# Four more dense source sets in a graph layer, with their counts built by halves of the source blocks

**Trace summary.** How to read it: one execution, slowest core, us unless ns; L and a number is a source line. 1 busy time by engine, 2 the same in 40 slices (tenths; PEclk the granted TensorE clock), 3 DMA queues, 4 the chain that set the end, 5 groups by cost and what they waited for, 6 DMA issues and landing times.

```text
span 1783.2 us, 35081 instructions
## 1 busy us (share of the span) xinstructions
PE 1569.7 (88%) x11607; PEld 1216.7 (68%) x11607; DVE 1116.1 (63%) x4250; ACT 792.6 (44%) x2024; POOL 1235.8 (69%) x1268
## 2 busy tenths in 40 slices
PE   1298999889996599999999999999999999999998
PEld 1155566567775377777777777777777777777777
DVE  8743333245541377777777777777777767777775
ACT  4744444333441144444444444444444444444443
POOL 1277777777777777777777777777777777777500
PEclk9999999999997699999999999999999999999999
DMA  6666666655558434444443444444344444434300
GB/s 216 212 180 186 186 189 189 182 176 154 151 157 252 139 116 123 123 123 125 123 124 116 123 125 122 124 123 119 118 124 123 124 124 122 124 114 124 100 19 9
DMA packets 142607, 245.42 MB, mean 138 GB/s; under 512 B 27342, under 2 KB 95358, under 8 KB 142430
## 3 DMA queue, kind: packets, MB, share of 16 engines
q0 software_dynamic: 60240, 164.58, 32.0%
q1 hardware_dynamic: 82190, 78.59, 13.5%
HBM read 210.97 MB, written 32.09 MB: 136 GB/s over the span
## 4 chain that ended last, share of the span: by engine, by line
POOL 43%; PE 26%; issue 15%; DVE 9%; DMA 3%; ACT 2%; POOLq 0%; SPq 0%; DVEq 0%
POOL sb_ring L675 43%; PE ps_expert L968 4%; PE ps_hidden L957 4%; PE ps_hidden L850 3%; PE ps_zone L788 3%; PE ps_zone L790 3%; DMA sb_ring<-xn_table,sb_idx 2%; PE ps_proj L895 2%; PE ps_zone L735 1%; ACT sb_adjacency L1071 1%; PE ps_turned L749 1%; DVE sb_stats L1260 1%; PE ps_turned L743 1%; PE ps_proj L922 1%; DVE sb_arena L1329 1%
## 5 line engine op out<-in xcount | busy, mean ns | idle before, releaser
L675 POOL DMA_INDIRECT sb_ring<-xn_table,sb_idx x1255 | 1227.8, 978 | 443.0 <-issue 434.5
L957 PE MATMUL ps_hidden<-sb_arena 128*128 128x128 f32 x3136 | 430.7, 281 | 0.0
L957 PEld LDWEIGHTS ps_hidden<-sb_arena 128*128 128x128 f32 x3136 | 396.5, 192 | 45.7 <-issue 29.9
L968 PE MATMUL ps_expert<-sb_arena,sb_stage 128*128 128x256 f32 x1568 | 411.0, 385 | 2.7 <-DVE sb_arena L1677 2.1
L1146 ACT ACTIVATE sb_stage<-ps_hidden,sb_b_col 128x128 f32<-128x128 f32 x784 | 244.5, 363 | 340.0 <-PE ps_hidden L957 338.8
L968 PEld LDWEIGHTS ps_expert<-sb_arena,sb_stage 128*128 128x128 f32 x1568 | 268.8, 191 | 26.6 <-issue 5.3
L1677 DVE SCALAR_TENSOR_TENSOR sb_arena<-ps_expert,sb_small,sb_arena 128x256 f32<-128x256 f32 x392 | 188.8, 482 | 74.3 <-PE ps_expert L968 58.1
L788 PE MATMUL ps_zone<-sb_arena,sb_adjacency 128*121 128x256 f16 x686 | 158.5, 275 | 2.2 <-ACT sb_adjacency L1071 2.1
L790 PE MATMUL ps_zone<-sb_arena,sb_adjacency 128*121 128x257 f16 x686 | 158.2, 275 | 0.0
L735 PE MATMUL ps_zone<-sb_ring,sb_onehot 128*32 128x256 f16 (+1 forms) x2126 | 95.8, 280 | 33.5 <-DMA sb_ring<-xn_table,sb_idx 32.8
L735 PEld LDWEIGHTS ps_zone<-sb_ring,sb_onehot 128*32 128x32 f16 x2126 | 40.6, 95 | 90.5 <-issue 85.0
(11 more groups left out here) (185 smaller groups left out, 2164.5 us busy)
## 6 DMA issues: line engine op xcount, KB each, us to landing
sb_ring<-xn_table,sb_idx POOLq DMA_INDIRECT x1255, 2.8
keys_values<-sb_stage SPq DMA_DIRECT2D x49, 256.0 KB, 2.5
sb_stage<-keys_values SPq DMA_DIRECT2D x96, 128.0 KB, 2.9
sb_sums<-x SPq DMA_DIRECT2D x7, 896.0 KB, 10.0
sb_stage<-x SPq DMA_DIRECT2D x49, 128.0 KB
xn_transposed<-sb_stage SPq DMA_DIRECT2D x49, 128.0 KB
sb_arena<-xn_transposed SPq DMA_DIRECT2D x49, 128.0 KB
sb_arena<-x SPq DMA_DIRECT2D x49, 128.0 KB, 3.1
```

The costliest lines, as they stand in the source:

```text
L675: pool.indirect_dma_start(ring3[:, place, 0:2 * D], None, table, bass.IndirectOffsetOnAxis(tile_idx, 0)).then_inc(signal, 16)
L957: mm = pe.matmul(hidden[e % 2][:, j * P:(j + 1) * P], w1_sb[:, e, c, j * P:(j + 1) * P], halves(tokens_t[b % 2])[:, c, :], start=c == 0, s ...
L968: mm = pe.matmul(expert[e % 2][:, 0:D], halves(act_h[e % len(act_h)])[:, c, :], w2_sb[:, e, c, :], start=c == 0, stop=c == KC - 1, skip_gr ...
```

**Old kernel.**

| | before |
|---|---|
| time, median of 3 | 1785.22 us (1783.87 to 1786.93) |
| the profiled execution | 1785.23 us, span 1783.2 us, granted TensorE clock 0.978 |
| PE busy | 1569.7 us, 88% |
| PE weight loads | 1216.7 us, 68% |
| POOL busy | 1235.8 us, 69% (gathers: 1227.8 us) |
| DVE busy | 1116.1 us, 63% |
| ACT busy | 792.6 us, 44% |
| chain that ended last | POOL 43%, PE 26%, issue 15%, DVE 9%, DMA 3%, ACT 2% |

**Task.**

```python
xn = _layernorm(x)
neigh_sum = segment_sum(xn[src], dst, num_segments=6250)      # 200000 edges
deg = segment_sum(ones_like(dst), dst, num_segments=6250)
h = concat([xn, neigh_sum / maximum(deg, 1)]); g = normalize(relu(h @ W + b))
x = x + g + linear_attention(xn)          # softmax of k over nodes, of q over 32 features
x = x + moe(_layernorm(x))                # 8 experts, top 2, 256 -> 256 -> 256, all computed
```

**Change tried.** There are 18 dense sets for 14, so 396 tiles are dense and 1167 are gathered. The counts of a set are built for one half of the source blocks (24 or 25 of 49) at a time: all 11 groups of the first half, then all of the second. After the first three groups of a half, each further group stands between chunks of three blocks (six matmuls) of products of the half before it; three banks of PSUM hold groups as before. The one-hot matrices are made for each half, in batches of three groups: the key compare covers only the half's columns, and the low compare is made twice, once for each half. A unit of b1 gets 4.6 tiles for 4.4 and 3.3 of dense budget for 2.5, one of b2 3.6 for 3.4 and 3.85 for 3.1, a build (now of one half) costs 0.23 in that plan, and an expert step gets 2.06 tiles for 2.4. A few scratch arrays of the start move, with one more wait on VectorE there.

```diff
-SETS = 14
+SETS = 18
...
-DOH_RING = 8
-DOH_BATCH = 4
-MULT_CHUNK = 7
+BUILD_LEAD = 3
+MULT_CHUNK = 3
+BATCH_GROUPS = 3
+BATCH_TILES = BATCH_GROUPS * GROUP_TILES
+HALF_BATCHES = -(-SET_GROUPS // BATCH_GROUPS)
+DOH_RING = 2 * BATCH_TILES
...
-B1_TILES, B2_TILES = 4.4, 3.4
-B1_DENSE, B2_DENSE = 2.5, 3.1
-BUILD_COST, HI_COST, FINISH_COST = 0.46, 0.23, 0.6
+B1_TILES, B2_TILES = 4.6, 3.6
+B1_DENSE, B2_DENSE = 3.3, 3.85
+BUILD_COST, HI_COST, FINISH_COST = 0.23, 0.23, 0.6
 HEAD0_TILES = (4, 4, 8)
-MAIN_RATE, MAIN_CHUNK = 2.4, 8
+MAIN_RATE, MAIN_CHUNK = 2.06, 8
...
+def chunks_of(half):
+
+    hi = HALF_HI[half]
+    stops = [*range(hi.start + MULT_CHUNK, hi.stop - MULT_CHUNK + 1, MULT_CHUNK), hi.stop]
+    return [range(a, b) for a, b in zip([hi.start] + stops, stops)]
+
+
 def dense_pieces():
 
+
     pieces = []
-    for s in range(SETS):
-        for g in range(SET_GROUPS):
-            pieces.append((BUILD_COST, Build(s, g)))
-            if g == 2 and s:
-                pieces.append((FINISH_COST, Finish(s - 1)))
-        for h in range(0, BLOCKS, MULT_CHUNK):
-            pieces.append((HI_COST * MULT_CHUNK, Mult(s, range(h, h + MULT_CHUNK))))
-    return pieces + [(FINISH_COST, Finish(SETS - 1))]
+    for s, half in itertools.product(range(SETS + 1), (0, 1)):
+        builds = [(BUILD_COST, Build(s, half, g)) for g in range(SET_GROUPS)] if s < SETS else []
+        of = s if half else s - 1
+        mults = [(HI_COST * len(c), Mult(of, c)) for c in chunks_of(1 - half)] if 0 <= of < SETS else []
+        pieces += builds[:BUILD_LEAD]
+        if half and s:
+            pieces.append((FINISH_COST, Finish(s - 1)))
+        for m, b in itertools.zip_longest(mults, builds[BUILD_LEAD:]):
+            pieces += [p for p in (m, b) if p]
+    return pieces
+
+
+def builds_through(batch):
+
+    half, n = divmod(batch, HALF_BATCHES)
+    return half * SET_GROUPS + min((n + 1) * BATCH_GROUPS, SET_GROUPS)
...
+            def build_group(p):
+                half = p.set * 2 + p.half
+                q = half * SET_GROUPS + p.group
+                batch, first = half * HALF_BATCHES + p.group // BATCH_GROUPS, p.group % BATCH_GROUPS * GROUP_TILES
+                pe.wait_ge(dense_onehots, batch + 1)
+                wait(pe, half_evicted, q - BUILD_BUFS + 1)
+                keys = HALF_KEYS[p.half].stop - HALF_KEYS[p.half].start
+                for n in range(GROUP_TILES):
+                    place = batch % 2 * BATCH_TILES + first + n
+                    mm = pe.matmul(build[q % BUILD_BUFS][:, 0:keys], lo_onehot3[:, place, :],
+                                   key_onehot3[:, place, 0:keys], start=n == 0, stop=n == GROUP_TILES - 1,
+                                   skip_group_check=True)
+                mm.then_inc(half_built, 1)
 
             def multiply(s, chunk):
-                first_half = chunk.stop <= HALF_HI[0].stop
-                pe.wait_ge(half_evicted, (s + 1) * SET_GROUPS * 2 - first_half)
+                half = chunk.start >= HALF_HI[1].start
+                pe.wait_ge(half_evicted, (s * 2 + half + 1) * SET_GROUPS)
                 wait(pe, set_copied, s)
...
-                        for h in (0, 1):
-                            q = (p.set * SET_GROUPS + p.group) * 2 + h
-                            act.wait_ge(half_built, q + 1)
-                            to = adj3[:, HALF_HI[h].start:HALF_HI[h].stop,
-                                      p.group * GROUP_SPAN:(p.group + 1) * GROUP_SPAN]
-                            keys = HALF_KEYS[h].stop - HALF_KEYS[h].start
-                            act.activation(to, build[q % BUILD_BUFS][:, 0:keys].rearrange(
-                                "p (h c) -> p h c", c=GROUP_SPAN), ACT.Copy).then_inc(half_evicted, 1)
+                        q = (p.set * 2 + p.half) * SET_GROUPS + p.group
+                        act.wait_ge(half_built, q + 1)
+                        to = adj3[:, HALF_HI[p.half].start:HALF_HI[p.half].stop,
+                                  p.group * GROUP_SPAN:(p.group + 1) * GROUP_SPAN]
+                        keys = HALF_KEYS[p.half].stop - HALF_KEYS[p.half].start
+                        act.activation(to, build[q % BUILD_BUFS][:, 0:keys].rearrange(
+                            "p (h c) -> p h c", c=GROUP_SPAN), ACT.Copy).then_inc(half_evicted, 1)
...
+            def make_dense_onehots(batch):
+
+                if batch >= SETS * 2 * HALF_BATCHES:
                     return
-                place = t % DOH_RING
-                if t >= DOH_RING:
-                    dve.wait_ge(half_built, (t + DOH_BATCH - DOH_RING) // GROUP_TILES * 2)
-                compare(lo_onehot3[:, place:place + DOH_BATCH, :], iota16[:, :], lo_pairs3[:, t:t + DOH_BATCH, :], P)
-                compare(key_onehot3[:, place:place + DOH_BATCH, :], iota_key[:, :],
-                        rel_pairs[:, t:t + DOH_BATCH, :], KEY_COLS).then_inc(dense_onehots, 1)
-
-            dense_lead = DOH_RING // DOH_BATCH
-            for n in range(dense_lead):
+                of, n = divmod(batch, HALF_BATCHES)
+                first = of // 2 * SET_TILES + n * BATCH_TILES
+                tiles, place = min(BATCH_TILES, SET_TILES - n * BATCH_TILES), batch % 2 * BATCH_TILES
+                cols = (HALF_KEYS[0].stop, HALF_COLS)[of % 2]
+                if batch >= 2:
+                    dve.wait_ge(half_built, builds_through(batch - 2))
+                compare(lo_onehot3[:, place:place + tiles, :], iota16[:, :], lo_pairs3[:, first:first + tiles, :], P)
+                compare(key_onehot3[:, place:place + tiles, 0:cols],
+                        iota_key[:, HALF_KEYS[of % 2].start:HALF_KEYS[of % 2].start + cols],
+                        rel_pairs[:, first:first + tiles, :], cols).then_inc(dense_onehots, 1)
+
+            for n in (0, 1):
                 make_dense_onehots(n)
 
...
-                        t = (p.set * SET_GROUPS + p.group + 1) * GROUP_TILES
-                        if t % DOH_BATCH == 0:
-                            make_dense_onehots(t // DOH_BATCH - 1 + dense_lead)
+                        if p.group % BATCH_GROUPS == BATCH_GROUPS - 1 or p.group == SET_GROUPS - 1:
+                            make_dense_onehots((p.set * 2 + p.half) * HALF_BATCHES + p.group // BATCH_GROUPS + 2)
```

More of the change, by code:

```diff
@@ L1 @@
+import itertools
 import math
@@ L48 @@
 HALF_KEYS = [slice(h.start * GROUP_SPAN, h.stop * GROUP_SPAN) for h in HALF_HI]
+HALF_COLS = KEY_COLS - HALF_KEYS[1].start
 BUILD_BUFS = 3
-DOH_RING = 8
-DOH_BATCH = 4
-MULT_CHUNK = 7
+BUILD_LEAD = 3
[4 more added lines that the diff above has]
+DOH_RING = 2 * BATCH_TILES
 GATHER_TILES = EDGE_TILES - DENSE_TILES
@@ L81 @@
 LAG = 2
-assert BLOCKS == CHUNK * CHUNKS and DENSE_TILES % DOH_BATCH == 0
+assert BLOCKS == CHUNK * CHUNKS
 C_EYE = P
@@ L102 @@
 Unit = namedtuple("Unit", "kind block tiles before after")
-Build = namedtuple("Build", "set group")
+Build = namedtuple("Build", "set half group")
 Mult = namedtuple("Mult", "set chunk")
@@ L259 @@
 USE = {name: n for n, name in enumerate(use_order())}
-HALF_OF = {(s, g, h): (s * SET_GROUPS + g) * 2 + h for s in range(SETS) for g in range(SET_GROUPS) for h in (0, 1)}
 def windows_of(b):
@@ L327, in gps_kernel @@
         lo_onehot = sb("lo_onehot", DOH_RING * P, F16)
-        key_onehot = sb("key_onehot", DOH_RING * KEY_COLS, F16)
+        key_onehot = sb("key_onehot", DOH_RING * HALF_COLS, F16)
         idx = sb("idx", TILES, I32)
@@ L421, in gps_kernel @@
         row_number, row_float = set_sb[0:1, 0:GROUP_SPAN], set_sb[0:1, GROUP_SPAN:2 * GROUP_SPAN]
-        PLACE_SLOT = RING - 8
+        PLACE_SLOT = RING - 10
         place_row = ring[0:1, PLACE_SLOT * (2 * D + 1):RING * (2 * D + 1)].bitcast(F32)[:, 0:SETS * SET_ROWS]
@@ L425, in gps_kernel @@
         far = before_adj[:, 0:TILES]
-        group_rel, group_out, src_hi, src_lo = (
-            before_adj[:, TILES + n * DENSE_TILES:TILES + (n + 1) * DENSE_TILES] for n in range(4))
+        group_rel, group_out = (
+            before_adj[:, TILES + n * DENSE_TILES:TILES + (n + 1) * DENSE_TILES] for n in range(2))
+        src_hi, src_lo = dist[:, 0:DENSE_TILES], dist[:, DENSE_TILES:2 * DENSE_TILES]
         mean_var = small[:, 0:2 * GROUP_MOST].rearrange("p (b c) -> p b c", c=2)
@@ L763, in dense @@
                     if isinstance(p, Build):
-                        build_group(p.set * SET_GROUPS + p.group)
+                        build_group(p)
                     elif isinstance(p, Mult):
@@ L768, in dense @@
                         place_set(p.set)
-            def build_group(g):
-                pe.wait_ge(dense_onehots, g * GROUP_TILES // DOH_BATCH + 1)
-                for h in (0, 1):
[L773 to L781, removed]
+            def build_group(p):
[11 more added lines that the diff above has]
+                mm.then_inc(half_built, 1)
             def multiply(s, chunk):
-                first_half = chunk.stop <= HALF_HI[0].stop
-                pe.wait_ge(half_evicted, (s + 1) * SET_GROUPS * 2 - first_half)
```

(18 more changed lines are left out.)

**Forecast.** The prediction took TensorE and gathers both as close to full in b1 and b2, and gathers as pacing the expert steps. Expert steps -30, b1 and b2 +25, behind the last set -5: -10 us, 1775 us, range 1742 to 1808.

**Effect.** Change in run time: -0.37%.

The changed kernel takes 1777.7 us, median of 8 runs (1775.37 to 1779.8); the kernel before takes 1784.48 us beside it (1782.13 to 1786.93). The ratio is 0.9963 (95% interval 0.9952 to 0.9973): faster by 0.37%. The profiled execution has a span of 1775.6 us for 1783.2.

What follows compares the result with a forecast made beforehand.

Steps and rivals of the forecast that it cites:

- Expert steps, forecast -30: Expert steps: 2.06 tiles a step make them TensorE-bound, 2.87 us a step for about 2.95, some -30 us.
- the prediction's own sentence on the gathers: Expert steps before the change: 2.4 tiles a step at 1.25 us are 3.0 us, so gathers set the pace.
- b1 and b2, forecast +25: b1 and b2: four sets +64 us of TensorE, interleaving gives 25 to 35 back, 20 more tiles +27 of POOL; sum +25.
- the prediction's reading that both engines are close to full in b1 and b2: b1 and b2: TensorE 434 us busy of 490; POOL 342.0 us on 325 gathers, 99.0 idle between, almost all issue.
- Behind the last set, forecast -5: The stretch behind the last dense set: gains perhaps 5 us from a fuller ring.
- The slower end that was named: Dense units bound by POOL and TensorE in turn, +50 us, expert steps give back only 20: 1815 us; slower 0.35.

**Why the prediction came out right, and where its sum was wrong.**

**The main cause.** The kernel before ran its expert steps at the rate of its gathers: 2.4 tiles a step at 1.25 us each is 3.00 us, and a step took 3.00 us from 800 to 1560 us. Four more dense sets take 88 gathers out, and with them the rate is lowered to 2.06 tiles a step, which ask for 2.6 us of GpSimd; so a step is TensorE's, 2.87 us, and the expert steps shrink from 1153.7 to 1114.4 us. The sets are paid for on TensorE ahead of that: b1 and b2 end 34.6 us later. With 3.0 us saved in between, 39.3 + 3.0 - 34.6 leaves 7.6 us of span, 0.37% of the time.

**Expert steps, forecast -30, measured -39.3.** The mechanism was right: gathers paced the steps, and TensorE paces them after the change. With the rate put back to 2.4 in the changed kernel a step took 2.99 us again, the stage 1144.7 us, the whole 1806.8 us. So of the 39.3 us, 30.3 come with the lower rate and only 9.0 from having fewer tiles to gather at the old one. The step after the change was forecast at 2.87 us and is 2.87. The mis-sized term is the step before: the prediction took 2.95 us (1053 us for 358 steps), from an end of the gathering steps that it had only read off roughly. Counted by their "up" matmuls, these 358 steps took 1067.6 us, 2.98 us each: 2.93 in the first hundred, then the 3.0 that the prediction's own sentence on the gathers gave. 0.11 us over 358 steps is the 39 us.

**b1 and b2, forecast +25, measured +34.6.** The prediction named 64 us of TensorE for four sets and 25 to 35 us back for building them between products, and beside these 27 us of GpSimd for 20 more gathered tiles. Both sizes for TensorE came out: four more sets built whole, with two slots fewer in the ring of gathered rows, moved the end of b2 by 63.6 us, and building by halves took 29.0 us of that back. The step that failed is the sum: +64 with 25 to 35 us back is +29 to +39, and +25 was written down. The 63.6 us are a net figure: TensorE was busy for 71.2 us more (521.3 for 450.1), and waited 11.1 us less for rows (16.9 for 28.0).

**What the 29 us are, and why 14 sets do not give them.** Built whole, 18 sets made builds and products wait for evictions and one-hots for 26.9 us up to the first projection; by halves it is 11.1 us. TensorE was also busy for less time, 502.7 us for 521.3 with the same number of matmuls; busy time runs to modelled ends that overlap, so how much of the 29 us this is, and why, is not shown. With 14 sets and the old rates the same halves were worth 1.5 us in all (1782.9 us), at the edge of the noise: TensorE was freed and waited for gathered rows, 59.2 us for 28.0, and the 5.0 us by which b2 ended earlier came back as 4.7 us of longer expert steps. It fits that halves can give back only what GpSimd had been waiting for TensorE up to the first projection: 37.7 us with 18 sets built whole, where halves gave 29.0, and 5.8 us with 14, where they gave 5.0. After the change GpSimd waits 3.9 us there. So the prediction's reading that both engines are close to full in b1 and b2 holds before and after; TensorE is the slower one after the change, since 40 gathers fewer there moved the first projection by 7.6 us only.

**Behind the last set, forecast -5.** From the last product to the first projection it is 43.9 us before and 43.5 after; the first expert step then follows 3.0 us sooner. A fuller ring was the reason given, and it was not to be had, since GpSimd also worked back to back in b1 and b2: it waited 3.0 us for TensorE there from 90 to 530 us. With 40 tiles fewer in these units the stretch took 37.9 us, and the whole kernel 1772.9 us, so 4.6 and 3.6 tiles a unit are not the best split.

**The slower end that was named** (dense units bound by both engines in turn, +50 us, the steps giving back 20) did not come. Two errors, 9 us on the steps and 10 us on b1 and b2, cancelled: 1775 was forecast and 1777.7 measured. That the total came so close is luck.

**What was not run** is the kernel before with a lower rate alone, so it is not shown that the gain needed four more sets. Its plan spreads 859 tiles over the first 358 of 392 steps, and the last 27 steps, which carry none, took 2.47 us each. At 2.35 tiles a step the gathers would still set the pace (2.94 us a step) and end when they do now, but at step 366. That leaves eight steps fewer behind them: an estimated 20 us from these numbers, for the 7.6 us of the whole change. The last sums would then be ready closer to the steps that use them, which no run tried.

**What to carry to other kernels.**

Where one engine feeds another at a fixed share of each step, multiply that share by the feeder's cost and compare it with the step: if they are equal, suspect the feeder, however busy the other engine looks (TensorE was busy 94% of the time here), and test it by changing the share alone. Taking work from the feeder gave little at the old share: 30.3 of the 39.3 us came with the lower one. Freeing the engine that is not the feeder seems to pay only as far as the feeder has been waiting for it: the same reordering moved the end of b2 by 5.0 us at 14 sets, where GpSimd had waited 5.8 us, and by 29.0 us at 18, where it had waited 37.7.

**What the runs showed of the hardware.**

A gather's instruction on GpSimd is longer beside one-hot compares of VectorE, which have two fp16 inputs in SBUF: 1073 ns on average in b1 and b2, with many of them, and 950 ns in the expert steps. From 90 to 530 us of the changed kernel the 190 gathers that overlap such a compare take 1.16 us on average, and the 129 others 0.95; the overlap is 0.77 us on average and the loss 0.21, so a gather does not stand still for the whole of it. In the expert steps the 47 that overlap one take 0.97 and the others 0.95. The changed kernel's timeline, GpSimd from 299.5 us:

```profile
299.66 1.40 POOL L696 DMA_INDIRECT sb_ring<-xn_table,sb_idx  x1 [0.30 <-issue]
301.37 0.94 POOL L696 DMA_INDIRECT sb_ring<-xn_table,sb_idx  x1 [0.30 <-issue]
302.62 0.95 POOL L696 DMA_INDIRECT sb_ring<-xn_table,sb_idx  x1 [0.30 <-issue]
...
305.12 1.17 POOL L696 DMA_INDIRECT sb_ring<-xn_table,sb_idx  x1 [0.30 <-issue]
```

and VectorE:

```profile
299.54 0.70 DVE L1431 TENSOR_TENSOR sb_key_onehot<-sb_iota_key,sb_rel 128x1056 f16<-128x1056 f16 x1
300.16 0.42 DVE L1431 TENSOR_TENSOR sb_onehot<-sb_iota,sb_rel 128x512 f16<-128x512 f16 x1
301.55 0.16 DVE L1533 CAST sb_zone_deg<-ps_turned 128x1 f16<-128x1 f32 x1 [0.96 <-PE ps_turned L772]
...
305.39 1.01 DVE L1431 TENSOR_TENSOR sb_key_onehot<-sb_iota_key,sb_rel 128x1656 f16<-128x1656 f16 x1
```

The gathers at 299.66 and 305.12 us run beside compares and take 1.40 and 1.17 us; those at 301.37 and 302.62 us start when none runs and take 0.94 and 0.95. The Trainium skill, "SBUF — State Buffer", section "Who interferes with whom", says that a VectorE instruction with two SBUF inputs contends with a GpSimd instruction that reads SBUF. The trace agrees as far as the durations go, 1.40 us for 0.95. That the gather counts as such an instruction, because it reads its indices from `sb_idx`, is assumed here; and no run took the compares away, so it is seen and not shown by experiment.
